# A graph-layer kernel: a pack's scatter two steps behind with more buffers, the list sum copied by VectorE, the block's messages added after the first pack's step

## The chip, the cores and the metric

One core of one Trainium2 chip. The metric is the device time of the kernel in microseconds, the median of its runs. TensorE, VectorE, ScalarE, GpSimd and SyncE each run a program of their own, and the programs meet at semaphores, all set by hand in this kernel. In the profile TensorE is PE (its weight loads PEld), VectorE DVE, ScalarE ACT, GpSimd POOL and SyncE SP.

## The reference

A message-passing layer on a graph of N = 12500 nodes with 128 features and E = 412500 edges, which come sorted by destination. An edge from `src` to `dst` with weight `w` gives a hidden vector, the hidden vectors are summed at `dst`, and a residual and a LayerNorm follow:

```
x_i = x[src] * w[:, None];  x_j = x[dst]
h   = relu(concat([x_i, x_j], 1) @ W1 + b1)
out = zeros(N, 128).at[dst].add(h @ W2 + b2)
x   = layernorm(x + out)
```

The kernel computes two tables once, A = x @ W1[:128] and B = x @ W1[128:] + b1, so that an edge needs relu(w * A[src] + B[dst]). W2 is applied to sums of hidden vectors, not to each edge.

## The kernel before, in words

The edges are cut in two kinds of work that run side by side through a main stretch of 35 bodies of 8 blocks.

A **block** is 1024 edges (8 tiles of 128). GpSimd gathers its rows of A from DRAM, eight indirect DMAs per block (L825), up to eight blocks ahead. TensorE spreads the block's window of B (`spread_window`, L1588), VectorE forms w * A + B (`pre_hidden`, L1157), ScalarE takes the ReLU (`hidden`, L957) and makes the one-hots for the spreads (`spread_one_hots`, L935 and L940), TensorE sums the edges by node (`sum_edges`, L1598) and applies W2 (`messages`, L1606 and L1607), and VectorE adds the messages to the running sums (`add_sums`, L1167). `sum_edges` of a block waits for `add_sums` of the block before.

A **list** is 3840 edges whose rows of A come without a gather from DRAM. There are 33 lists. Body k counts list k (ranks, digits and places of its edges into slots: `prepare_list` L1237 to L1280, `find_digits` L1285, `ranks_before` L1617, `find_places` L1294 to L1304, `place_loads` L1634), consumes list k - 1 and finishes list k - 2. Consuming goes over 13 **packs** of slots. For a pack q the engines do:
- SyncE loads the pack's rows of A (`load_pack`, L634, 768 KB, a ring of three) and its row of slot words (`load_row`, L626). The slot words go out to DRAM first, after the body's start (`read_slots` L1313, `turn_slots` L1652, `slot_turned` L1016, L695), and come back.
- VectorE makes the one-hots that spread A (`spread_kinds`, L1322, waits for the row), ScalarE those of B (`spread_slots`, L975 and L980).
- TensorE gathers B (`gather_b`, L1679), ScalarE copies it into `slot_hid` (`copy_b`, L988), TensorE gathers A (`gather_a`, L1665), which writes the one bank `a_ps` and so waits until VectorE has read the pack before.
- VectorE multiplies and adds (`add_slots`, L1340) and makes the scatter's one-hot (`hot_slots`, L1330), ScalarE takes the ReLU (`hidden_slots`, L994), TensorE scatters the pack into the list's sum (`scatter_slots`, L1688).

`pack_steps(i)` gives the pack steps j of block i: -2 in block 0, -1 and 0 in block 1, then two a block (1 and 2, 3 and 4, ...), and 11, 12 and 13 in block 7. In step j TensorE does `gather_b(j + 1)`, `scatter_slots(j - 1)`, `gather_a(j + 1)`; VectorE `add_slots(j)`, `hot_slots(j)`, `spread_kinds(j + 2)`; ScalarE `hidden_slots(j - 1)`, `copy_b(j + 1)`, `spread_slots(j + 2)`. "The first pack" of a block is the first of its steps.

The order within a block, before. TensorE: ranks, messages of the block before, window spread of the next block, first pack step, sum of edges, second pack step, placing. VectorE: digits, one-hots, `pre_hidden`, `add_sums`, (in block 0 of a body the finished list's sum, L1373), `find_places`, both pack steps. ScalarE: sums, ReLU, one-hots, both pack steps. At the start of a body ScalarE copies the finished list's sum out of PSUM (L1006) as soon as the last placing is done, and VectorE's `read_slots` waits for that copy, since both read bank 6. Bodies 3 to 32 are a loop with a branch back; the others stand unrolled.

Of the kernel before, what the change touches and what calls it, by code (L numbers as in the profile page):

```python
# [13 lines left out]
P = 128  # L14
# [15 lines left out]
SPARE = 11264  # L30
# [52 lines left out]
def gnn_kernel(nc, x, src, dst, edge_weight, W1, b1, W2, b2, out):  # L83
# [39 lines left out]
    with ExitStack() as ctx:  # L123
# [111 lines left out]
        slot_hot = in_list_room(2 * 512).rearrange("p (r j w) -> p r j w", r=2, j=4)  # L235
        slot_hid = in_list_room(3 * 512).rearrange("p (r j d) -> p r j d", r=3, j=4)
# [626 lines left out]
        def _(act):  # L863
# [119 lines left out]
            def copy_b(k, q):  # L983

                act.wait_ge(b_gathered, k * PACKS - PACKS + q + 1)
                hold(act, list_scattered, k * PACKS - PACKS + q - 2 if q >= 3 else k * PACKS - PACKS)
                n = pack_kinds(q)
                nc.scalar.copy(slot_hid[:, q % 3, 0:n, :], b_ps[:, 0:n, :]).then_inc(b_copied, 1)  # L988

            def hidden_slots(k, q):  # L990

                act.wait_ge(slot_z, k * PACKS - PACKS + q + 1)
                here = slot_hid[:, q % 3, 0:pack_kinds(q), :]
                nc.scalar.activation(here, here, ACT.Relu).then_inc(slot_hidden, 1)  # L994

            def body(k, counts, consumes, finishes):
                for i in range(TILES):
# [4 lines left out]
                    if finishes and i == 0:  # L1002
                        act.wait_ge(list_scattered, k * PACKS - PACKS)
                        act.wait_ge(loaded, (min(k, LISTS) if isinstance(k, int) else k) * SLICES)
                        hold(act, list_turned, k - 2)
                        nc.scalar.copy(list_sum[:, :], list_ps).then_inc(list_copied, 1)  # L1006
                        act.wait_ge(list_counted, k - 1)
                        act.sem_inc(go, 1)
                        nc.scalar.activation(list_diag[:, :], ident[:, :], ACT.Copy,
                                             scale=count_all[:, bass.ds(k + (STD - 2), 1)]).then_inc(list_diag_ready, 1)  # L1010
# [66 lines left out]
        def _(dve):  # L1077
# [230 lines left out]
            def read_slots(k):  # L1308

                dve.wait_ge(loaded, k * SLICES)  # L1310
                hold(dve, list_copied, k - 1)
# [14 lines left out]
            def hot_slots(k, q):  # L1326

                n = pack_kinds(q)
                hold(dve, list_scattered, k * PACKS - PACKS + q - 1 if q >= 2 else k * PACKS - PACKS)
                nc.vector.tensor_tensor(slot_hot[:, q % 2, 0:n, :], rank_ps.unsqueeze(1).broadcast_to((P, n, P)),  # L1330
                                        slot_meta[:, 1, 4 * q:4 * q + n].unsqueeze(2).broadcast_to((P, n, P)),
                                        ALU.is_equal).then_inc(hot_ready, 1)

            def add_slots(k, q):
# [3 lines left out]
                for j in range(pack_kinds(q)):  # L1338
                    here = slot_hid[:, q % 3, j, :]
# [4 lines left out]
            def body(k, counts, consumes, finishes):  # L1344
                for i in range(TILES):
# [6 lines left out]
                    if finishes and i == 0:  # L1352
                        dve.wait_ge(b_spread_ready, k * PACKS - PACKS)
# [10 lines left out]
                    pre_hidden(s, i)  # L1364
                    if not (isinstance(s, int) and s == 0):
# [15 lines left out]
                    if consumes:  # L1381
                        for j in pack_steps(i):
                            if 0 <= j < PACKS:
                                add_slots(k, j)
                                hot_slots(k, j)
                            if j + 2 < PACKS:
                                spread_kinds(k, j + 2)
# [121 lines left out]
        def _(pe):  # L1509
# [173 lines left out]
            def scatter_slots(k, q):  # L1683
# [3 lines left out]
                for j in range(pack_kinds(q)):  # L1687
                    last = nc.tensor.matmul(list_ps, slot_hid[:, q % 3, j, :], slot_hot[:, q % 2, j, :], start=False,  # L1688
# [39 lines left out]
            def pack_step(k, j):  # L1728
                if 0 <= j + 1 < PACKS:
                    gather_b(k, j + 1)  # L1730
                if 0 <= j - 1 < PACKS:
                    scatter_slots(k, j - 1)
                if 0 <= j + 1 < PACKS:
                    gather_a(k, j + 1)

# [63 lines left out]
```

## Time and profile before

| | |
|---|---|
| median of 3 runs | 3441.86 us (3438.69 to 3450.96) |
| the profiled execution | 3444.84 us |
| its span, first to last instruction | 3443.0 us |
| mean granted TensorE clock | 0.882 of full speed |
| busy: PE, DVE, POOL, ACT | 80%, 77%, 62%, 57% |
| DMA, mean over the span | 210 GB/s |

Busy shares are averages over the whole span. The main stretch is made of 35 like bodies, so one body read in order of time tells more: each engine's line gives a start, a duration, and the idle time before it with what ended that. Matmuls overlap in the pipeline, so for TensorE the distance from start to start is the cost of a group.

### The profile page before, as it was taken

The page shows a single profiled execution, that of the slowest core. Times are in us where ns is not written, and L with a number is a line of the kernel's source. Part 1 is how long each engine was busy: PE and PEld are TensorE (multiplying, and loading weights), DVE is VectorE, ACT ScalarE, POOL GpSimd, SP SyncE. Part 2 cuts the span into 40 slices and gives each one's busy share as a digit, 9 for nine tenths or more (in the row PEclk, how much of TensorE's full clock was granted, in tenths as well). Part 3 has the DMA queues.
Part 4 walks back from the last instruction along what each step waited for, and adds up shares of the span by engine and source line. Part 5 has one row for each costly group of instructions (what it writes and reads, how often), then busy time and mean ns, then how long its engine had stood idle before and what let it go on. Part 6 is the DMA issues. An engine that isn't in the chain of part 4 may idle for free.

```text
span 3443.0 us, 105807 instructions
## 1 busy us (share of the span) xinstructions
PE 2763.4 (80%) x33694; PEld 2557.2 (74%) x33694; DVE 2656.3 (77%) x8316; ACT 1976.5 (57%) x4275; POOL 2150.9 (62%) x2288
## 2 busy tenths in 40 slices
PE   6556888888888888888888888888888888888883
PEld 5445887777777887777777777877788777777782
DVE  3666887888788888888888887888888888887656
ACT  4544655555555665555555555555566555555556
POOL 3655666666666666666666666666666666666640
PEclk8756999999999999999999999999999999999975
DMA  8667877777777777877777777777777787777745
GB/s 264 205 173 211 222 219 212 212 206 218 212 214 212 215 214 220 225 217 213 209 206 217 209 213 205 217 210 216 212 219 210 222 222 216 212 211 204 223 107 149
DMA packets 941474, 722.40 MB, mean 210 GB/s; under 512 B 205674, under 2 KB 902248, under 8 KB 940961
## 3 DMA queue, kind: packets, MB, share of 16 engines
q1 hardware_dynamic: 867898, 563.59, 58.6%
q0 software_dynamic: 71680, 146.94, 15.7%
q8 instruction: 331, 5.42, 0.7%
q10 hardware_dynamic: 1383, 4.95, 0.4%
q14 instruction: 182, 1.49, 0.1%
HBM read 676.15 MB, written 39.00 MB: 208 GB/s over the span
## 4 chain that ended last, share of the span: by engine, by line
PE 45%; DVE 24%; issue 18%; ACT 6%; DMA 3%; DVEq 2%; SPq 1%; ACTq 0%; POOL 0%; POOLq 0%
PE bank L1665 13%; PE bank L1598 12%; DVE arrays L1157 7%; PE bank L1688 7%; DVE spare L1340 5%; PE bank L1679 3%; PE bank L1588 3%; PE bank L1634 2%; PE bank L1617 2%; ACT apart L935 2%; DVE spare L1330 2%; DVE arrays L1302 1%; DVE arrays L1294 1%; ACT spare L994 1%; PE bank L1607 1%
## 5 line engine op out<-in xcount | busy, mean ns | idle before, releaser
L825 POOL DMA_INDIRECT rows<-A_tab,src_now x2240 | 2132.7, 952 | 1123.6 <-issue 633.0
L1665 PE MATMUL bank<-spare,arrays 128*128 128x128 bf16 x9900 | 626.3, 220 | 43.7 <-DVE spare L1340 41.2
L1665 PEld LDWEIGHTS bank<-spare,arrays 128*128 128x128 bf16 x9900 | 581.5, 98 | 66.9 <-issue 64.3
L1688 PE MATMUL bank<-spare 128*128 128x128 f32 x3300 | 458.5, 283 | 213.0 <-ACT spare L994 211.0
L1598 PE MATMUL bank<-arrays 128*128 128x64 f32 x4480 | 628.0, 300 | 0.9 <-DVE sumT L1167 0.5
L1598 PEld LDWEIGHTS bank<-arrays 128*128 128x128 f32 x4480 | 599.5, 215 | 10.3 <-issue 9.8
L1157 DVE SCALAR_TENSOR_TENSOR arrays<-rows,meta_now,bank 128x128 f32<-128x128 f32 x2240 | 601.4, 342 | 3.8 <-PE bank L1588 3.8
L988 ACT COPY spare<-bank 128x512 f32<-128x512 f32 (+1 forms) x429 | 240.1, 560 | 602.6 <-PE bank L1679 587.6
L1340 DVE SCALAR_TENSOR_TENSOR spare<-bank,spare 128x128 f32<-128x128 f32 x1650 | 464.4, 343 | 154.7 <-PE bank L1665 144.4
L1688 PEld LDWEIGHTS bank<-spare 128*128 128x128 f32 x3300 | 399.7, 192 | 242.2 <-issue 234.3
L957 ACT ACTIVATE arrays<-arrays 128x1024 f32<-128x1024 f32 x280 | 295.9, 1057 | 372.7 <-DVE arrays L1157 362.1
L1679 PE MATMUL bank<-spare,arrays 128*128 128x128 bf16 x4950 | 364.3, 223 | 0.0
L1588 PE MATMUL bank<-b_part,spread 64*128 64x128 bf16 x6720 | 280.9, 240 | 67.7 <-DVE arrays L1157 54.0
L1679 PEld LDWEIGHTS bank<-spare,arrays 128*128 128x128 bf16 x4950 | 310.1, 101 | 26.1 <-issue 4.3
L975 ACT ACTIVATE arrays<-arrays,lane 128x512 bf16<-128x512 bf16 (+1 forms) x429 | 302.6, 705 | 18.5 <-DMA arrays<-slot_tab 18.5
L1297 DVE TENSOR_TENSOR spare<-spare,bank 128x1000 bf16<-128x1000 bf16 (+1 forms) x264 | 296.7, 1124 | 0.0
L1588 PEld LDWEIGHTS bank<-b_part,spread 64*128 64x128 bf16 x6720 | 227.9, 106 | 92.6 <-issue 61.9
L994 ACT ACTIVATE spare<-spare 128x512 f32<-128x512 f32 (+1 forms) x429 | 257.5, 600 | 58.9 <-DVE spare L1340 58.9
L1322 DVE TENSOR_SCALAR arrays<-arrays,lane 128x512 bf16<-128x512 bf16 (+1 forms) x858 | 269.2, 357 | 19.5 <-DMA arrays<-slot_tab 19.5
L1330 DVE TENSOR_TENSOR spare<-bank,spare 128x512 f32<-128x512 f32 (+1 forms) x429 | 283.4, 661 | 0.0
L980 ACT ACTIVATE arrays<-arrays 128x512 bf16<-128x512 bf16 (+1 forms) x429 | 263.3, 614 | 13.6
L1167 DVE TENSOR_TENSOR sumT<-sumT,bank 128x64 f32 x280 | 61.8, 221 | 226.5 <-PE bank L1607 214.6
(156 smaller groups left out, 3292.9 us busy)
## 6 DMA issues: line engine op xcount, KB each, us to landing
spare<-A_tab SPq DMA_DIRECT2D x396, 768.0 KB
arrays<-slot_tab SPq DMA_DIRECT2D x396, 256.0 KB
rows<-A_tab,src_now POOLq DMA_INDIRECT x2240
at_row<-at_tab SPq DMA_DIRECT2D x560, 64.0 KB
b_part<-B_tab SPq DMA_DIRECT2D x560, 48.0 KB
spare<-A_tab SPq DMA_DIRECT2D x66, 192.0 KB
B_tab<-arrays SPq DMA_DIRECT2D x24, 384.0 KB, 2.8
A_tab<-spare SPq DMA_DIRECT2D x24, 384.0 KB, 2.8
```

Of the source, the lines that this page charges most:

```text
L825: nc.gpsimd.indirect_dma_start(out=rows[:, slot, t, :], out_offset=None, in_=A_tab, in_offset=bass.IndirectOffsetOnAxis(ap=src_now[:, slot ...
L957: nc.scalar.activation(here, here, ACT.Relu).then_inc(hid_ready, 1)
L975: nc.scalar.activation(b_apart[:, 0:n], slot_row[:, q % 4, 1, 0:n], ACT.Square, bias=lane[:, 2:3]).then_inc(b_apart_ready, 1)
L1157: last = nc.vector.scalar_tensor_tensor(out=hid[:, slot % 2, t, :], in0=rows[:, slot, t, :], scalar=meta_now[:, slot % RING, 1, t:t + 1], ...
L1297: nc.vector.tensor_tensor(load[:, i % 2, 0:n, :, :], digits[:, i * SLICE:i * SLICE + n, :].unsqueeze(3).broadcast_to((P, n, KINDS, WORDS)) ...
L1330: nc.vector.tensor_tensor(slot_hot[:, q % 2, 0:n, :], rank_ps.unsqueeze(1).broadcast_to((P, n, P)), slot_meta[:, 1, 4 * q:4 * q + n].unsqu ...
L1340: last = nc.vector.scalar_tensor_tensor(out=here, in0=a_ps[:, j, :], scalar=slot_w[:, 4 * q + j:4 * q + j + 1], in1=here, op0=ALU.mult, op ...
L1588: last = nc.tensor.matmul(pre_ps[:, h * HALF + i, :], spread[half, slot % 2, i, :], b_part[half, slot, part, :], start=(part == 0), stop=( ...
L1598: last = nc.tensor.matmul(win_ps[:, 0:WINDOW], hid[:, slot % 2, t, :], onehot[:, slot, t, :], start=(t == 0), stop=(t == TILES - 1))
L1665: last = nc.tensor.matmul(a_ps[:, j, :], a_spread[:, q % 2, c, j * P:(j + 1) * P], a_pack[:, q % 3, 2 * j + c, part, :], start=(c == 0 and ...
L1679: last = nc.tensor.matmul(b_ps[:, j, :], b_spread[:, q % 2, j * P:(j + 1) * P], b_list[:, part, :], start=(part == 0), stop=(part == 2))
L1688: last = nc.tensor.matmul(list_ps, slot_hid[:, q % 3, j, :], slot_hot[:, q % 2, j, :], start=False, stop=False, skip_group_check=True)
```

## The change

- The ring of `slot_hid` (the packs' hidden vectors) grows from 3 to 4 and that of `slot_hot` (the scatter's one-hots) from 2 to 3 buffers; `SPARE`, the room they lie in, grows with them.
- TensorE scatters pack j - 2 in step j instead of j - 1. The last step does packs 11 and 12.
- The list sum is copied by VectorE behind `read_slots`, not by ScalarE; `read_slots` no longer waits for that copy.
- VectorE does the first pack step of a block between `pre_hidden` and `add_sums`; the other steps stay at the block's end.

```diff
-SPARE = 11264
+SPARE = 12288
-        slot_hot = in_list_room(2 * 512).rearrange("p (r j w) -> p r j w", r=2, j=4)
-        slot_hid = in_list_room(3 * 512).rearrange("p (r j d) -> p r j d", r=3, j=4)
+        slot_hot = in_list_room(3 * 512).rearrange("p (r j w) -> p r j w", r=3, j=4)
+        slot_hid = in_list_room(4 * 512).rearrange("p (r j d) -> p r j d", r=4, j=4)
...
@@ ScalarE, copy_b and body
-                hold(act, list_scattered, k * PACKS - PACKS + q - 2 if q >= 3 else k * PACKS - PACKS)
+                hold(act, list_scattered, k * PACKS - PACKS + q - 3 if q >= 4 else k * PACKS - PACKS)
...
                     if finishes and i == 0:
-                        act.wait_ge(list_scattered, k * PACKS - PACKS)
-                        act.wait_ge(loaded, (min(k, LISTS) if isinstance(k, int) else k) * SLICES)
-                        hold(act, list_turned, k - 2)
-                        nc.scalar.copy(list_sum[:, :], list_ps).then_inc(list_copied, 1)
...
@@ VectorE, read_slots, hot_slots and body
-                hold(dve, list_copied, k - 1)
...
-                hold(dve, list_scattered, k * PACKS - PACKS + q - 1 if q >= 2 else k * PACKS - PACKS)
+                hold(dve, list_scattered, k * PACKS - PACKS + q - 2 if q >= 3 else k * PACKS - PACKS)
...
                     if finishes and i == 0:
+                        dve.wait_ge(list_scattered, k * PACKS - PACKS)
+                        dve.wait_ge(loaded, (min(k, LISTS) if isinstance(k, int) else k) * SLICES)
+                        hold(dve, list_turned, k - 2)
+                        nc.vector.tensor_copy(list_sum[:, :], list_ps).then_inc(list_copied, 1)
...
                     pre_hidden(s, i)
+                    stepped = list(pack_steps(i)) if consumes else []
+                    for j in stepped[:1]:
+                        pack_step(k, j)
                     if not (isinstance(s, int) and s == 0):
                         add_sums(s - 1)
...
-                    if consumes:
-                        for j in pack_steps(i):
-                            if 0 <= j < PACKS:
-                                add_slots(k, j)
-                                hot_slots(k, j)
-                            if j + 2 < PACKS:
-                                spread_kinds(k, j + 2)
+                    for j in stepped[1:]:
+                        pack_step(k, j)
+
+            def pack_step(k, j):
+                if 0 <= j < PACKS:
+                    add_slots(k, j)
+                    hot_slots(k, j)
+                if j + 2 < PACKS:
+                    spread_kinds(k, j + 2)
...
@@ TensorE, pack_step
                 if 0 <= j + 1 < PACKS:
                     gather_b(k, j + 1)
-                if 0 <= j - 1 < PACKS:
-                    scatter_slots(k, j - 1)
+                if 0 <= j - 2 < PACKS:
+                    scatter_slots(k, j - 2)
                 if 0 <= j + 1 < PACKS:
                     gather_a(k, j + 1)
+                if j - 2 == PACKS - 2:
+                    scatter_slots(k, PACKS - 1)
```

The indices `q % 3` and `q % 2` of the two rings become `q % 4` and `q % 3` throughout.

## Rows read from the trace of the kernel before

**Rows 1.** The page's costliest groups: line, engine, operation; busy, mean ns; idle before, releaser.
```profile
L825 POOL DMA_INDIRECT rows<-A_tab,src_now x2240 | 2132.7, 952 | 1123.6 <-issue 633.0
```
**Rows 2.** List of waits, whole span: total us, times, longest.
```profile
DVE sumT L1167 <- PE bank L1607: 214.6, 221, 5.6
PE bank L1688 <- ACT spare L994: 211.0, 196, 1.6
...
DVE spare L1267 <- issue: 99.3, 29, 4.2
```
**Rows 3.** Busy time by stretch: blocks 2 to 6 of one body.
```profile
core 0: us, PE busy (x) PEld busy (x) DVE busy (x) ACT busy (x) POOL busy (x), PEclk, DMA share, GB/s
2055.12:2112.68 57.56, 50.87 (x705) 48.35 (x707) 49.48 (x145) 37.93 (x81) 38.14 (x41) 1.00 0.79 220
```
**Rows 4.** Order of time, TensorE, a two-pack block: start, us, operation, count, idle.
```profile
2078.15 0.84 PE L1588 MATMUL bank<-b_part,spread 64*128 64x128 bf16 x24
2078.93 0.87 PE L1679 MATMUL bank<-spare,arrays 128*128 128x128 bf16 x12
2080.78 1.13 PE L1688 MATMUL bank<-spare 128*128 128x128 f32 x8 [0.98 <-ACT spare L994]
2082.13 1.50 PE L1665 MATMUL bank<-spare,arrays 128*128 128x128 bf16 x24 [0.22 <-DVE spare L1340]
2083.47 1.95 PE L1598 MATMUL bank<-arrays 128*128 128x64 f32 x16
2085.25 0.85 PE L1679 MATMUL bank<-spare,arrays 128*128 128x128 bf16 x12
2085.94 1.11 PE L1688 MATMUL bank<-spare 128*128 128x128 f32 x8
2086.89 1.50 PE L1665 MATMUL bank<-spare,arrays 128*128 128x128 bf16 x24
...
2089.09 0.35 PE L1606 MATMUL bank<-win_sum,w_sb 128*128 128x64 f32 x2
```
**Rows 5.** Order of time, VectorE, the same block.
```profile
2078.35 0.22 DVE L1167 TENSOR_TENSOR sumT<-sumT,bank 128x64 f32 x1 [0.95 <-PE bank L1607]
...
2080.87 1.12 DVE L1340 SCALAR_TENSOR_TENSOR spare<-bank,spare 128x128 f32<-128x128 f32 x4
...
2083.67 1.13 DVE L1340 SCALAR_TENSOR_TENSOR spare<-bank,spare 128x128 f32<-128x128 f32 x4 [0.56 <-PE bank L1665]
...
2086.70 2.15 DVE L1157 SCALAR_TENSOR_TENSOR arrays<-rows,meta_now,bank 128x128 f32<-128x128 f32 x8
2089.80 0.22 DVE L1167 TENSOR_TENSOR sumT<-sumT,bank 128x64 f32 x1 [0.95 <-PE bank L1607]
```
**Rows 6.** Order of time, ScalarE, the same block.
```profile
2077.44 1.06 ACT L957 ACTIVATE arrays<-arrays 128x1024 f32<-128x1024 f32 x1 [0.43 <-DVE arrays L1157]
...
2080.02 0.61 ACT L994 ACTIVATE spare<-spare 128x512 f32<-128x512 f32 x1
```
**Rows 7.** Order of time, TensorE, ScalarE, VectorE, the start of the same body.
```profile
2027.85 0.38 PE L1634 MATMUL bank<-spare 128*128 128x250 bf16 x2
...
2039.44 3.67 PE L1598 MATMUL bank<-arrays 128*128 128x64 f32 x16
...
2028.34 0.27 ACT L1006 COPY spare<-bank 128x128 f32<-128x128 f32 x1 [2.41 <-PE bank L1634]
...
2028.73 0.26 DVE L1313 COPY spare<-bank 128x100 f32<-128x100 f32 x1 [2.92 <-ACT spare L1006]
...
2033.82 0.19 DVE L1267 TENSOR_TENSOR spare<-spare 128x30 f32<-128x30 f32 x1 [3.17 <-issue]
...
2037.82 0.22 DVE L1167 TENSOR_TENSOR sumT<-sumT,bank 128x64 f32 x1
```
**Rows 8.** Order of time, issue of slot rows on SyncE's queue, and VectorE's wait.
```profile
2036.26 2.30 SPq L626 DMA_DIRECT2D arrays<-slot_tab  x4
...
3230.14 1.94 SPq L626 DMA_DIRECT2D arrays<-slot_tab  x4
...
3233.67 0.64 DVE L1322 TENSOR_SCALAR arrays<-arrays,lane 128x512 bf16<-128x512 bf16 x2 [6.54 <-DMA arrays<-slot_tab]
```

More of the change, by code:

```diff
@@ L985, in copy_b @@
                 act.wait_ge(b_gathered, k * PACKS - PACKS + q + 1)
-                hold(act, list_scattered, k * PACKS - PACKS + q - 2 if q >= 3 else k * PACKS - PACKS)
+                hold(act, list_scattered, k * PACKS - PACKS + q - 3 if q >= 4 else k * PACKS - PACKS)
                 n = pack_kinds(q)
-                nc.scalar.copy(slot_hid[:, q % 3, 0:n, :], b_ps[:, 0:n, :]).then_inc(b_copied, 1)
+                nc.scalar.copy(slot_hid[:, q % 4, 0:n, :], b_ps[:, 0:n, :]).then_inc(b_copied, 1)
             def hidden_slots(k, q):
                 act.wait_ge(slot_z, k * PACKS - PACKS + q + 1)
-                here = slot_hid[:, q % 3, 0:pack_kinds(q), :]
+                here = slot_hid[:, q % 4, 0:pack_kinds(q), :]
                 nc.scalar.activation(here, here, ACT.Relu).then_inc(slot_hidden, 1)
@@ L1328, in hot_slots @@
                 n = pack_kinds(q)
-                hold(dve, list_scattered, k * PACKS - PACKS + q - 1 if q >= 2 else k * PACKS - PACKS)
-                nc.vector.tensor_tensor(slot_hot[:, q % 2, 0:n, :], rank_ps.unsqueeze(1).broadcast_to((P, n, P)),
+                hold(dve, list_scattered, k * PACKS - PACKS + q - 2 if q >= 3 else k * PACKS - PACKS)
+                nc.vector.tensor_tensor(slot_hot[:, q % 3, 0:n, :], rank_ps.unsqueeze(1).broadcast_to((P, n, P)),
                                         slot_meta[:, 1, 4 * q:4 * q + n].unsqueeze(2).broadcast_to((P, n, P)),
@@ L1338, in add_slots @@
                 for j in range(pack_kinds(q)):
-                    here = slot_hid[:, q % 3, j, :]
+                    here = slot_hid[:, q % 4, j, :]
                     last = nc.vector.scalar_tensor_tensor(out=here, in0=a_ps[:, j, :], scalar=slot_w[:, 4 * q + j:4 * q + j + 1],
@@ L1687, in scatter_slots @@
                 for j in range(pack_kinds(q)):
-                    last = nc.tensor.matmul(list_ps, slot_hid[:, q % 3, j, :], slot_hot[:, q % 2, j, :], start=False,
+                    last = nc.tensor.matmul(list_ps, slot_hid[:, q % 4, j, :], slot_hot[:, q % 3, j, :], start=False,
                                             stop=False, skip_group_check=True)
```

## The prediction

> **What bounds the kernel now.** I read the page first, then the list of waits, then one body of the main stretch in order of time, engine by engine, and last the busy shares of that stretch. No engine is full in the page's shares, so the question is which order of waits sets the pace. The list of waits names two that matter and one that is a fixed toll: VectorE waits for TensorE's messages (221 times, 214.6 us), TensorE's scatter waits for ScalarE's ReLU (196 times, 211.0 us), and VectorE stands 29 times for some 3 us on "issue" in the middle of a list's preparation [rows 2]. Of the eight blocks of a body, five (blocks 2 to 6) carry two packs each and take 57.56 us together, 11.5 us each, with TensorE busy 50.87 and VectorE 49.48 of it at full clock [rows 3].
>
> In such a block the pace is one loop. TensorE goes from its first gather of A (2082.13) without a gap through the sum of edges, gather of B, scatter, second gather of A, placing and ranks to the messages at 2089.09: 6.96 us [rows 4]. VectorE adds the messages (2078.35 in the block before), places the slice, and does the first pack's multiply-add at 2080.87, and TensorE's gather at 2082.13, which overwrites the same bank, waits for it [rows 4, 5]. From the messages at 2077.64 (one period, 11.45, before 2089.09) to 2082.13 is 4.49. 6.96 + 4.49 = 11.45, exactly the distance of two adds of messages, 2078.35 to 2089.80 [rows 5]. A second loop runs close behind: end of the block's multiply-add, ScalarE's ReLU, two one-hot passes and then the previous pack's ReLU (2077.44 to 2080.02 and 0.61 more), scatter at 2080.78, gather, VectorE's second pack, next block's multiply-add [rows 4 to 6]. From 2080.78 to the gather 0.95 (as 2085.94 to 2086.89), the gather 1.50, from VectorE's second pack to the end of its next multiply-add 5.18 (2083.67 to 2088.85), and 3.34 to the next scatter (2077.44 to 2080.78): 10.97 us.
>
> **Work without waits.** TensorE: gather of B to scatter takes 1.85 us with the wait (2078.93 to 2080.78) and 0.69 without (2085.25 to 2085.94); scatter to gather of A 1.35 against 0.95. So 1.16 + 0.40 = 1.56 of 11.45 is waiting, and 9.89 is its own work [rows 4]. VectorE has idle stretches of 0.95 and 0.56, so 9.94 of work; start to start, where neighbours overlap a little, it is nearer 9.8 [rows 5]. GpSimd's gathers need 952 ns and mostly about 0.3 us of issue each: (2132.7 + 633.0) / 2240 is 1.23 us, 9.9 per block, 79 per body of eight [rows 1].
>
> **The change, part by part.**
>
> *First pack ahead of the messages.* VectorE now does the multiply-add of pack j0 right behind the block's own. Its A was gathered by the second gather of the block before (2075.44 in this pattern, 11.45 before 2086.89), so nothing is waited for. Counting from TensorE's window spread at 0: VectorE's pack ends at about 1.1, TensorE wants the bank at 0.78 + 0.69 + 0.95 = 2.42. The first loop is cut. What is queued behind the moved pack is the add of messages (now at about 2.3) and behind that TensorE's sum of edges, which needs the add's bank free and comes at 2.42 + 1.34 = 3.76 (1.34 is 2082.13 to 2083.47): 1.4 us of cover. If that cover went, each further microsecond would cost one.
>
> *Scatter two steps behind.* The scatter at 1.47 now takes a pack whose ReLU ended in the block before; the one at 6.23 takes a pack whose ReLU is done at about 3.2. Both waits of TensorE go, 1.56 us, and the second loop with them. The added buffers only make this order legal (VectorE's one-hot and ScalarE's copy now wait for the scatter three steps back, long done) and cost nothing. What is late next: TensorE itself at 9.89, VectorE at 9.8 to 9.9. ScalarE has the second pack's B copied 1 us before VectorE wants it, so it stays off the path. I take 9.9 us per block. In block 2 one scatter falls away besides, but VectorE's 9.9 holds there. Five blocks: 57.56 - 49.5 = 8.1 us less per body.
>
> *End of a body.* The last block now holds four scatters (packs 9 to 12) where it held three: 0.95 us more. Its waits ahead of the sum of edges go; if they are those of a steady block, 1.16 or 1.56, that is 0.2 to 0.6 less in all, and I take 0.4.
>
> *List sum on VectorE.* Now TensorE's last placing starts at 2027.85, ScalarE copies at 2028.34, VectorE reads the slots at 2028.73 [rows 7]. The hop over ScalarE (0.39) goes; VectorE takes on a copy, about 0.2 start to start, and two or three register operations. I count 0.1 less, with bounds of 0.4 less (all hidden) and 0.4 more (a copy at its full 0.27 and slow issue). VectorE's stall of 3.17 us before 2033.82 stays: it comes only in the 29 rounds entered by the loop's branch back, and the branch is still there [rows 2, 7]. The Trainium skill (VectorE: DVE Perf Modes, Specifications) places ScalarE nearer to PSUM and VectorE nearer to SBUF, a rule against this move; the rows show 0.27 us for ScalarE's copy of 128 columns and 0.26 for VectorE's of 100 from the same bank [rows 7]. By the rule I would count the hop as no gain, 3 us more over the kernel; by the rows, what I wrote.
>
> *A step that is moved into a new wait.* The pack's step also issues the spread of pack j0 + 2, and in block 0 of a body the only step is that spread for pack 0. It needs slot row 0 from DRAM and now stands ahead of the add of messages. The rows are issued at 2036.26 [rows 8]. Only the last body shows a landing: issued 3230.14, VectorE released at 3233.67, 3.53 us later [rows 8]. So in the usual body row 0 lands at 2039.8, while VectorE reaches the wait at the end of its multiply-add, at 2037.9 (the add at 2037.82 overlaps it) [rows 7]. It waits 1.9, spreads (0.6) and adds the messages (0.2); with handshakes TensorE's sum of edges starts near 2040.7 instead of 2039.44 [rows 7]. 1.2 us more per body, between 0 (rows land while something else holds) and 2.5 (VectorE's whole delay passes on).
>
> **Sum.** Per body with packs: -8.1 - 0.4 - 0.1 + 1.2 = -7.4 us. 33 lists: -244. The first bodies, whose rows come later, and the last, whose wait is 6.54 us, give back some 7: -237. Against the profiled execution's 3444.84 that is 3208; the median of the runs shown is 3 us lower: 3205.
>
> **The rivals.**
> *DMA takes the place of the waits.* The five blocks have a DMA share of 0.79 [rows 3]; squeezed to 49.5 us it is 0.92. Loads of packs are 768 KB and only three fit. If transfers stretch so that the share stays at 0.85, a block takes 10.7: 4 us of each body go, 3337. For it: bursts. Against: no pack load ends a wait in the steady blocks now. The Trainium skill (DMA: Bandwidth & Descriptors, Bandwidth) puts the HBM limit of a core near 358 GB/s; the rows give 220, which becomes 256, so by that page this rival fails.
> *The second loop stays* because some step of ScalarE is still one too late: a block takes 10.97, five save 2.7, the body 2.0: 3376. Against: I find each needed ReLU at least 2 us early.
> *More is gained:* row 0 is there in time or VectorE's delay is hidden: 3165.
> *The change does nothing measurable* (VectorE's waits move to the gathers, 1.5 us each): 3440.
> *Slower: TensorE loses its clock in the fuller blocks.* The level in the five blocks is 1.00, that is 2.4 GHz [rows 3]. In block 0, after TensorE has stood for most of 7 us, the same 16 matmuls of the sum of edges take 3.67 us instead of 1.95, the 1.2 GHz level [rows 4, 7]. A two-pack block at 1.2 GHz would need 9.89 x 1.88 = 18.6, 8.7 more. The new wait in block 0 lengthens TensorE's pause there; if that let the low level last one block longer per body, 8.7 would eat the 7.4 gained: about +1.3 x 33, 3485. It decides from 0.85 of a block per body. Against: block 0 has TensorE working again on both sides of the wait, and it would be some 1.2 us longer, not 9.
>
> **How the numbers follow.** Forecast (3175 to 3240) 0.61; DMA 0.12; second loop 0.10; more gained 0.08; nothing 0.04; slower 0.05. The range takes in the forecast, the larger gain and the DMA case: 3150 to 3340, 0.81. A change of 0.5% is about the least a measurement here can tell. Faster 0.91, same 0.04, slower 0.05.
>
> **What would show it.** Right: adds of messages 9.9 us apart in the two-pack blocks; no wait of the scatter for ReLU nor of the first gather for VectorE; VectorE idle about 2 us before the first spread of a body, by the slot rows' DMA; the 3 us on issue still there 29 times. Wrong: an idle stretch before a gather ended by a pack's load (DMA), blocks near 11 (second loop), or more than the present share of the low clock. The forecast fails most easily where several near-full engines must mesh: TensorE 9.89, VectorE 9.9 and GpSimd 9.9 leave each other no slack.

## The result: 3346.05 us, 2.9% faster, less than half of what was forecast

The changed kernel takes 3346.05 us (median of 4 runs, 3324.80 to 3348.14); the kernel before, run beside it, 3440.28 (4 runs, 3431.69 to 3450.96). The ratio is 0.9711, with a 95% interval from 0.9663 to 0.9759. The forecast was 3205 with a range from 3150 to 3340: the sign was right, the size was not, and the time lies outside the range.

The head of the page of the kernel after: span, busy time by engine, then the granted clock and the DMA share in 40 slices.

```profile
span 3346.3 us, 105746 instructions
PE 2751.8 (82%) x33694; PEld 2586.9 (77%) x33694; DVE 2634.2 (79%) x8349; ACT 1966.2 (59%) x4242; POOL 2149.6 (64%) x2288
PEclk8756888889998988888888888889998888888965
DMA  8666888888788888887878787878787888877835
L825 POOL DMA_INDIRECT rows<-A_tab,src_now x2240 | 2131.8, 952 | 1028.4 <-issue 639.7
```

The last line answers to [rows 1]: GpSimd's gathers are busy for the same time, and it only waits less. No engine is full here either, so the list of waits comes next (us in total, times, longest). It answers to [rows 2].

```profile
POOL rows L825 <- DMA src_now<-col_src: 357.6, 136, 24.4
...
DVE arrays L1317 <- DMA arrays<-slot_tab: 226.1, 33, 13.2
PE bank L1602 <- DVE sumT L1163: 209.2, 33, 13.1
...
DVE arrays L1142 <- DMA b_part<-B_tab: 53.6, 42, 9.2
...
DVE sumT L1163 <- PE bank L1611: 30.0, 10, 5.6
```

The two pacing waits of [rows 2] are all but gone: VectorE's for the messages fell from 214.6 us to 30.0, and the scatter's for ScalarE's ReLU is not in the list. VectorE's stall on "issue" at what was line 1267 is gone too, which the forecast had said would stay. In their place stands a new pair, once per body: VectorE waits for slot row 0 (line 1317, the spread that the change put ahead of the add of messages), and TensorE's sum of edges (line 1602) waits for VectorE's add (line 1163). 226.1 us over 33 bodies is 6.9 us each.

One body in order of time: VectorE from the read of the slots (line 1308) to the add, then TensorE's sum of edges, then the issues on SyncE's queue; the last figure of a line is idle time ahead of it and what ended it. It answers to [rows 7].

```profile
1789.56 0.26 DVE L1308 COPY spare<-bank 128x100 f32<-128x100 f32 x1 [3.02 <-PE bank L1638]
...
1791.59 0.18 DVE L1263 TENSOR_TENSOR spare<-spare 128x30 f32<-128x30 f32 x1
...
1793.51 2.15 DVE L1153 SCALAR_TENSOR_TENSOR arrays<-rows,meta_now,bank 128x128 f32<-128x128 f32 x8
1802.02 0.62 DVE L1317 TENSOR_SCALAR arrays<-arrays,lane 128x512 bf16<-128x512 bf16 x2 [6.37 <-DMA arrays<-slot_tab]
1802.93 0.22 DVE L1163 TENSOR_TENSOR sumT<-sumT,bank 128x64 f32 x1 [0.29 <-issue]
...
1803.29 3.65 PE L1602 MATMUL bank<-arrays 128*128 128x64 f32 x16 [6.03 <-DVE sumT L1163]
...
1789.16 1.42 SPq L634 DMA_DIRECT2D spare<-A_tab  x2
1792.39 0.87 SPq L695 DMA_DIRECT2D slot_tab<-spare  x2
1798.31 2.53 SPq L626 DMA_DIRECT2D arrays<-slot_tab  x4
```

The three SyncE lines at the end tell where the row is. The slots are stored at 1792.39 (line 695), their landing lets the rows be issued at 1798.31 (line 626), 5.9 us later, and VectorE is released 3.7 us after that. Line 1263 is the instruction that stood 3.17 us on issue [rows 7]; now it runs 2.03 us after the read of the slots, without a gap.

**Where the time went, block by block.** I took the start of each block's window spread on TensorE (line 1588, after it 1592) and averaged the distance to the next one over bodies 4 to 31. The forecast's column is its own sum, put into the same intervals.

| interval | before | forecast | after |
|---|---|---|---|
| block 0 to 1 | 7.44 | 8.6 | 14.38 |
| 1 to 2 | 9.16 | 9.2 | 10.35 |
| 2 to 3, 3 to 4, 4 to 5 | 11.54, 11.45, 11.45 | 9.9 each | 9.74, 9.91, 9.90 |
| 5 to 6, 6 to 7 | 11.80, 11.28 | 9.9 each | 10.49, 10.17 |
| 7 to 0 | 17.71 | 17.2 | 13.80 |
| body, us | 91.83 | 84.4 | 88.74 |
| of it at TensorE's lower clock level | 15.6 | | 21.6 |

The body is 4.3 us longer than forecast, and 4.3 x 33 = 142 is the whole miss (3346 - 3205 = 141). It is made up of +5.8 in block 0, +1.2 in block 1, +0.7 in the five two-pack blocks and -3.4 at the end of the body. The two-pack blocks, whose loops were the heart of the forecast, came out as worked out; what failed stands in the main around the list's preparation.

Busy time by stretch (us, busy of PE, PEld, DVE, ACT, POOL with counts, granted clock, DMA share, GB/s): block 0 and block 1 of that body.

```profile
1795.80:1809.83 14.03, 7.62 (x53) 6.88 (x54) 6.64 (x19) 4.35 (x10) 10.60 (x12) 0.50 0.75 209
1809.83:1820.22 10.39, 10.20 (x125) 9.65 (x127) 8.27 (x26) 6.68 (x15) 6.62 (x7) 0.79 0.71 198
```

TensorE is busy 7.62 us of 14.03, all of it at 0.50 of full clock (the 1.2 GHz level), and the low level reaches into block 1.

### The profile page after: what moved, and what is told of

It is laid out like the page before. It is cut to its first block and busy times, and to the rows that moved or that the text cites. A ratio compares the mean times of both kernels' runs of the same rounds, so it can differ in the third digit from the quotient of the medians.

```text
span 3346.3 us, 105746 instructions
## 1 busy us (share of the span) xinstructions
PE 2751.8 (82%) x33694; PEld 2586.9 (77%) x33694; DVE 2634.2 (79%) x8349; ACT 1966.2 (59%) x4242; POOL 2149.6 (64%) x2288
## 5 line engine op out<-in xcount | busy, mean ns | idle before, releaser
L1669 PE MATMUL bank<-spare,arrays 128*128 128x128 bf16 x9900 | 647.7, 224 | 0.0
L1669 PEld LDWEIGHTS bank<-spare,arrays 128*128 128x128 bf16 x9900 | 611.5, 101 | 4.1
L1692 PE MATMUL bank<-spare 128*128 128x128 f32 x3300 | 450.2, 283 | 0.0
L1317 DVE TENSOR_SCALAR arrays<-arrays,lane 128x512 bf16<-128x512 bf16 (+1 forms) x858 | 268.6, 355 | 226.1 <-DMA arrays<-slot_tab 226.1
L1683 PE MATMUL bank<-spare,arrays 128*128 128x128 bf16 x4950 | 376.8, 227 | 2.3
L1592 PEld LDWEIGHTS bank<-b_part,spread 64*128 64x128 bf16 x6720 | 235.3, 107 | 158.1 <-issue 134.1
L1683 PEld LDWEIGHTS bank<-spare,arrays 128*128 128x128 bf16 x4950 | 316.4, 103 | 33.7 <-issue 6.5
L994 ACT ACTIVATE spare<-spare 128x512 f32<-128x512 f32 (+1 forms) x429 | 257.1, 599 | 10.1 <-DVE spare L1335 9.7
L1142 DVE TENSOR_TENSOR arrays<-bank,meta_now 128x512 f32<-128x512 f32 x280 | 190.9, 682 | 54.2 <-DMA b_part<-B_tab 53.6
```

What stands on the lines that cost most here:

```text
L1592: last = nc.tensor.matmul(pre_ps[:, h * HALF + i, :], spread[half, slot % 2, i, :], b_part[half, slot, part, :], start=(part == 0), stop=( ...
L1669: last = nc.tensor.matmul(a_ps[:, j, :], a_spread[:, q % 2, c, j * P:(j + 1) * P], a_pack[:, q % 3, 2 * j + c, part, :], start=(c == 0 and ...
L1683: last = nc.tensor.matmul(b_ps[:, j, :], b_spread[:, q % 2, j * P:(j + 1) * P], b_list[:, part, :], start=(part == 0), stop=(part == 2))
L1692: last = nc.tensor.matmul(list_ps, slot_hid[:, q % 4, j, :], slot_hot[:, q % 3, j, :], start=False, stop=False, skip_group_check=True)
```

## The experiments

Questions, in order: which of the three edits gives and takes; whether the spread of pack 0 ahead of the add is what costs 6 us; why VectorE's stall on issue is gone; and why the slot row takes so long. All times are medians; each ratio is to the kernel before, run on the same chip in the same group.

**1. The scatter two steps behind and the larger rings, alone.**

```
-                if 0 <= j - 1 < PACKS:
-                    scatter_slots(k, j - 1)
+                if 0 <= j - 2 < PACKS:
+                    scatter_slots(k, j - 2)
 ...
```

> The kernel before with the scatter two steps behind and the two rings grown, alone. Theory (the pace of a two-pack block was one loop of messages, add, slice, first pack, gather of A): that loop stays, so the blocks stay at 11.45 us, though the scatter's wait for ReLU goes; the whole within 15 us of before. VectorE's stall of 3 us on issue stays, as its code moved by nothing. Rival (the scatter's wait for ReLU was the pace): blocks near 10.3 us, about 190 us less in all.

3448.15 us, ratio 1.0026 (0.9994 to 1.0059). The two-pack blocks stayed at 11.45. The end of the body shrank from 17.71 to 15.93 us, but blocks 0 and 1 grew by 0.5 us each and block 2 by 0.8, so that the body stayed at 91.8. TensorE's waits for the ReLU went and the time did not: the first loop alone holds the pace, and VectorE's wait for the messages is still there.

```profile
DVE sumT L1167 <- PE bank L1607: 207.4, 205, 5.6
...
DVE spare L1267 <- issue: 30.1, 17, 2.5
```

The stall on issue, expected to stay, shrank to 30.1 us in 17 rounds, from 99.3 in 29 [rows 2], though the branch is where it was. That was the first sign that the branch does not fix its size.

**2. The copy of the list sum on VectorE, alone.**

```
-                        nc.scalar.copy(list_sum[:, :], list_ps).then_inc(list_copied, 1)
+                        nc.vector.tensor_copy(list_sum[:, :], list_ps).then_inc(list_copied, 1)
```

> The kernel before with the list sum copied by VectorE, alone. Theory (the body's start waits for the slot row from DRAM, and VectorE's stall of 3 us on issue ran beside it): the stall goes, as it did in the changed kernel, because VectorE's code has moved; VectorE then waits for the row at the end of block 0 instead, and all gains at most 1 us per body, 0 to 35 us in all. Rival (the stall was on the path by itself): 29 x 3.2 = about 95 us less.

3437.28 us, ratio 0.9994 (0.9975 to 1.0012): nothing that can be measured, and the forecast's 0.1 us per body would be no more. The expectation that the stall goes with the moved code fell. It only stands two instructions earlier in the list's steps (line 1260 here was line 1264 before):

```profile
DVE spare L1260 <- issue: 109.0, 29, 4.4
```

**3. The first pack ahead of the add of messages, alone.**

```
                     pre_hidden(s, i)
+                    stepped = list(pack_steps(i)) if consumes else []
+                    for j in stepped[:1]:
+                        pack_step(k, j)
                     if not (isinstance(s, int) and s == 0):
                         add_sums(s - 1)
```

> The kernel before with the first pack step ahead of the add of messages, alone (block 0's included). Theory: the first loop is cut and the second one (ReLU, scatter, gather, pack) sets the blocks at 10.97 us, five of them 2.7 us less per body; VectorE's stall stays and the wait for the slot row before the add of messages is 2 us, costing 1 to 3 us per body: 0 to 60 us less in all. Rival (the moved pack alone brings the whole gain): blocks at 9.9 us.

3473.25 us (2 runs), ratio 1.0100 (1.0049 to 1.0151): 1% slower, where 0 to 60 us less was expected. The middle blocks fell from 11.45 to 11.02 to 11.09 us, which is the second loop that the forecast put at 10.97. Against that stands block 0, from 7.44 to 9.59, with the wait for slot row 0 in all 33 bodies, and 3.5 us more per body at the lower clock level (19.1 against 15.6). This part of the change by itself loses, by block 0. In the other blocks it gains what lies between two loops of nearly the same length, and only both cuts together show what either is worth.

```profile
PE bank L1693 <- ACT spare L994: 212.6, 198, 1.6
...
DVE spare L1267 <- issue: 94.8, 29, 3.8
DVE arrays L1322 <- DMA arrays<-slot_tab: 85.4, 33, 12.7
```

**4. The kernel after, with block 0's step left at the end of the block.**

```
-                    for j in stepped[:1]:
+                    early = 0 if i == 0 else 1
+                    for j in stepped[:early]:
                         pack_step(k, j)
 ...
-                    for j in stepped[1:]:
+                    for j in stepped[early:]:
                         pack_step(k, j)
```

> The changed kernel, but block 0's step (the spread of pack 0, which waits for the slot row) stays at the block's end. Theory (this wait ahead of the add of messages holds TensorE's sum of edges for 6 us and lengthens the low clock): the first two intervals of a body fall from 14.2 to about 10.5 us together with a shorter low clock, 3 to 5 us per body, 100 to 160 us less than the changed kernel, near 3215. Rival (the row comes late anyway and sets the body's start wherever it is awaited): within 30 us of the changed kernel.

3209.44 us, ratio 0.9333 (0.9283 to 0.9383). One group of instructions, moved in one block of eight, is worth 137 us against the kernel after: the body went from 88.74 to 84.59 us, and block 0 from 14.38 to 10.60. VectorE still waits for the row, but now behind the add of messages, with TensorE's sum of edges already released:

```profile
DVE arrays L1317 <- DMA arrays<-slot_tab: 131.7, 33, 10.3
```

This is near the number of the forecast but not its working: blocks 0 and 1 are together 3.3 us longer than it had, and the end of the body is 3.5 shorter.

**5. The kernel before, with the first two pack loads issued behind the slot rows.** This tests what the stall on issue and the late row have in common.

```
-                            for q in range(2):
-                                load_pack(k, q, near)
                             sp.wait_ge(slots_copied, k)
 ...
                             for q in range(4):
                                 load_row(k, q)
+                            for q in range(2):
+                                load_pack(k, q, near)
```

> The kernel before, with the body's first two pack loads (768 KB each) issued behind the slot words' store and the first four slot rows, not ahead of them. Theory (VectorE's 3 us on issue at a body's start is an instruction fetch that stands behind those two loads on the DMA engines, and the slot words' trip to DRAM and back stands behind them too): the stall falls under 1 us, row 0 lands 3 us sooner against the body's start, and a body becomes 3 to 4.5 us shorter, 100 to 140 us in all, near 3320. Rival (the stall comes from where VectorE's code lies, or from the branch alone): the stall stays at 3.2 us and the whole is within 20 us of before.

3366.59 us, ratio 0.9779 (0.9755 to 0.9804). No instruction of any compute engine was touched, and two things moved. SyncE's queue in one body of the kernel before, the one of [rows 7, 8], and in one of this kernel:

```profile
2026.34 1.06 SPq L634 DMA_DIRECT2D spare<-A_tab  x2
2031.32 0.87 SPq L695 DMA_DIRECT2D slot_tab<-spare  x2
2036.26 2.30 SPq L626 DMA_DIRECT2D arrays<-slot_tab  x4
...
1987.28 0.87 SPq L693 DMA_DIRECT2D slot_tab<-spare  x2
1989.50 2.29 SPq L626 DMA_DIRECT2D arrays<-slot_tab  x4
1991.85 1.37 SPq L634 DMA_DIRECT2D spare<-A_tab  x2
```

From the store to the issue of the rows it is 2.2 us, where this body of the kernel before has 4.9 (4.7 in the mean) and the one of the kernel after 5.9. And VectorE's 3 us on issue is gone from the list of waits (29 rounds before). The end of the body fell from 17.71 to 14.35 us, and block 0 stayed (7.41). Block 1 gave back 1.0 (10.13); new in the list of waits are TensorE's for packs of A, 12.6 us in 17, and VectorE's for window loads grew from 13.4 us in 2 to 29.9 in 25. 72 us gained, against 100 to 140 expected.

**6. The kernel before, with the bytes of each pack load halved.** The list's values are then not the reference's: half of each pack's tile keeps an earlier pack. Only the first three loads of the first list and the short last pack of each list stay whole.

```
-                if q < PACKS - 1:
+                if q < PACKS - 1 and not (isinstance(k, int) and k == 1 and q < 3):
+                    sp.dma_start(a_pack[:, q % 3, 0:4, :, :].rearrange("p c k d -> p c (k d)"),
+                                 A3_rows[:, 8 * q:8 * q + 4, :]).then_inc(pack_loaded[q % 3], DMA)
+                elif q < PACKS - 1:
                     sp.dma_start(a_pack[:, q % 3, :, :, :].rearrange("p c k d -> p c (k d)"),
                                  A3_rows[:, 8 * q:8 * q + 8, :]).then_inc(pack_loaded[q % 3], DMA)
```

> The kernel before with only the halving of the pack loads' bytes (each 768 KB load brings its first 384 KB; the list's values are then not the reference's). Theory: what VectorE waits for on 'issue' is an instruction fetch that stands behind the first two pack loads in the DMA engines; with half their bytes in front the stall of 3.4 us falls to some 0.5 to 2 us in each of the 29 rounds, and the stores and rows of the slots get through sooner too. The two-pack blocks stay at 11.45 us (they are a loop of the engines), so the gain is 50 to 100 us, all at the end of a body and in its first block: 3340 to 3390. Rival: the stall has nothing to do with the pack loads' bytes; then it stays at 3.2 to 3.7 us in 29 rounds, and the time is 3410 to 3440.

3392.95 us, ratio 0.9842 (0.9816 to 0.9868), 3 us above the 3340 to 3390 expected, and the two-pack blocks at 11.45 as before. The stall (line 1270 is the line 1267 of before) fell into the range expected for it:

```profile
DVE spare L1270 <- issue: 57.0, 29, 3.1
```

So the stall is 3.4 us with whole loads ahead, 2.0 with half, and not in the list with none ahead (99.3 / 29, 57.0 / 29, experiment 5). What it waits for can be seen in the DMA view of the kernel before for the stall's last 2.5 us, 2031.5 to 2034:

```profile
DMA  9999999999997999997999999978996999888997
...
DMA packets 906, 0.83 MB, mean 330 GB/s; under 512 B 121, under 2 KB 848, under 8 KB 904
...
q14 instruction: 1, 0.01, 1.0%
```

The sixteen DMA engines are full (the first line has their busy share in tenths), and one packet of the instruction queue q14 comes through in that time. In the kernel before and in experiments 1, 2, 3 and 6, in every round stalled by more than 0.3 us, the waiting instruction starts 1.8 to 2.1 us after this packet, so the packet's arrival sets the stall. Against the read of the slots it comes at 3.2 us in the kernel before, in the mean of bodies 4 to 31, and at 1.8 with half loads. In experiment 1, where VectorE has already stood 3.8 us idle at the read and not 2.9, it comes at 1.0, and in the kernel after at the read itself, with the first pack load issued only 0.4 us ahead of it.

The Trainium skill (Runtime: NRT & Kernel Launch, Instruction fetch mechanics) says that a taken branch out of the loaded pages makes the engine wait for a DMA fetch. The trace agrees that the stall belongs to rounds entered by the branch, 29 of them. Its length is set by what lies ahead of the fetch.

**7. The kernel after, with the bytes of each pack load halved** (the same edit).

> The kernel after, in which each 768 KB load of a pack of A brings only its first half, 384 KB (the tile's other half keeps what an earlier pack left, so the list's values are not the reference's); all instructions, waits and their order stay. Theory: two causes, apart from each other. The slot row's way (issue of two stores, their landing, issue of four rows, landing) is latency, so the wait ahead of the add of messages in block 0 stays at over 4 us a body, and the first interval of a body stays over 12 us; only what SyncE and the window loads lose to a full DMA goes, some 1 to 1.5 us a body: 3295 to 3320 us. Rival: the row comes late because its packets stand behind the pack loads' bytes; then the wait falls to under 3 us a body, the first interval to under 11, and the time to 3200 to 3270.

3228.41 us, ratio 0.9380 (0.9337 to 0.9424): 118 us less than the kernel after, where my theory gave 26 to 51. The time lies in the rival's range (3200 to 3270); the wait, 4.4 us a body, and block 0, 11.87, lie between the two accounts:

```profile
DVE arrays L1320 <- DMA arrays<-slot_tab: 145.8, 33, 12.7
...
PE bank L1605 <- DVE sumT L1166: 123.0, 31, 12.6
```

From the store to the issue of the rows, in the mean of bodies 4 to 31: 6.2 us in the kernel after, 3.7 here, 2.1 to 2.2 wherever the packs stand behind (experiments 5, 8, 9, 10). The row's way is therefore some 2 us of latency for the store and 4 us of queue behind two pack loads, and then 3.7 us for the row itself. Blocks 5 and 6 came to 9.92 and 9.73, from 10.49 and 10.17.

**8. The kernel after with the two pack loads behind the rows** (the edit of 5).

> The changed kernel itself with the first two pack loads behind the first four slot rows. Theory: the wait for row 0 ahead of the add of messages falls from 6.4 us to about 2.5, so most of what block 0's step cost comes back: 3.5 to 5 us per body, 3190 to 3230. Rival as above: within 30 us of 3346.

3199.20 us, ratio 0.9309 (0.9275 to 0.9343), as expected. The wait for the row is 83.1 us in 33 bodies, 2.5 each, and block 0 takes 10.05. So the same code as the kernel after, with one of its causes taken away, gains what experiment 4 gains with the other. Neither "the spread was moved" nor "the row is late" is the cause by itself: the cost needs both.

**9. Both: block 0's step late, and the pack loads behind the rows.**

> The changed kernel with block 0's step at the block's end, and with the first two pack loads of a body issued behind the first four slot rows. Theory: VectorE no longer waits for row 0, which lands near 8.5 us after the slots are read instead of 12.4, and the first block of a body falls from 10.6 to about 7.5 us; 3 to 4 us per body less than with block 0's step late alone (3209): 3075 to 3110. Rival (row 0 is late by the chain of TensorE, ScalarE and store, not by the loads): within 30 us of 3209.

3188.72 us, ratio 0.9267 (0.9248 to 0.9286): short of the 3075 to 3110 expected. Block 0 fell to 7.42 us, as it should. But the other blocks stood at 10.1, and block 5 took 11.65:

```profile
DVE arrays L1142 <- DMA b_part<-B_tab: 144.4, 106, 9.6
```

The window loads now end a wait in 106 blocks, 144.4 us in all, against 53.6 us in 42 in the kernel after. Here waits for DMA do take the place of the others, as the forecast's rival had it.

**10. The same, with the next list's words loaded in block 6 instead of 4.**

```
-                    if i == 4 and counts and not beyond(k + 1, LISTS):
+                    if i == 6 and counts and not beyond(k + 1, LISTS):
```

> As the second of these, and the next list's words (3 small loads of 120-byte rows) are fetched in block 6 instead of block 4. Theory (in blocks 3 to 6 the DMA engines are full, SyncE stands up to 2.7 us in issuing, and VectorE's one-hots of blocks 6 and 7 wait for their loads, 1 us per body): 10 to 30 us less than the second. Rival (the pack loads alone fill the queue): the same within 10 us.

3141.38 us, ratio 0.9125 (0.9088 to 0.9161): 47 us less than 9, more than the 10 to 30 expected. Block 5 fell from 11.65 to 10.31 us; the window waits are 97.0 us in 87. SyncE's queue shows how these come about, here in one block of this kernel:

```profile
1875.00 1.65 SPq L589 DMA_DIRECT2D src_now<-col_src  x1
1876.85 0.37 SPq L593 DMA_DIRECT2D meta_now<-col_meta  x1
1877.41 1.16 SPq L600 DMA_DIRECT2D at_row<-at_tab  x2
1879.56 1.13 SPq L610 DMA_DIRECT2D b_part<-B_tab  x2
```

The src load is 4 KB, and its issue takes SyncE 1.65 us; its median over this kernel is 2.25 us (2.27 in experiment 9), in the kernel before 0.35. The window load is issued last and leaves with that delay.

**11. The halved loads in the kernel of experiment 4.**

> The same halved loads in the kernel that keeps block 0's step of the list at the block's end (3209 us with whole loads). Theory: with half the bytes the issue of the src load on SyncE falls from over 2 us back to about 0.4, the one-hots wait for no window load (37.5 us in 36 waits before), and the fifth to seventh intervals of 9.9, 10.3 and 9.95 us come to 9.8 to 9.9; 0.5 to 1.5 us a body, 3160 to 3190 us. Rival: the queue's bytes are not the limit, the intervals stay and the time stays at 3200 to 3215.

3085.67 us, ratio 0.8972 (0.8926 to 0.9018): 124 us less than with whole loads, where 20 to 50 were expected. The median issue of the src load is back at 0.35 us (1.01 with whole loads), the window waits are down to 12.1 us in 2, and blocks 5 and 6 take 9.95 and 9.73: that part is as the theory had it. What I had left out is again block 0, from 10.60 to 7.98 us, since the row comes 3 us sooner (wait 131.7 us to 46.6).

**12. Experiment 10, with SyncE issuing the window load first and the src load last.**

```
+                    if not beyond(s + 3, STD):
+                        load_window(s + 3, (i + 3) % RING)
+                        load_meta(s + 3, (i + 3) % RING)
+                        load_at(s + 3, (i + 3) % RING)
                     if not beyond(s + ROWS_RING - 1, STD) and not (isinstance(s, int) and s == 0):
                         load_src(s + ROWS_RING - 1, (i + ROWS_RING - 1) % ROWS_RING)
-                    if not beyond(s + 3, STD):
-                        load_meta(s + 3, (i + 3) % RING)
-                        load_at(s + 3, (i + 3) % RING)
-                        load_window(s + 3, (i + 3) % RING)
```

> The fastest kernel so far (block 0's step late, first two pack loads behind the rows, next list's words in block 6: 3141 us) with SyncE issuing a block's window load first, then words and positions, and the src load last, where the src load was first. Theory: the window load leaves 2 to 4 us earlier, the one-hots' waits for it (97.0 us in 87) fall under 40, and the time by 10 to 40 us: 3100 to 3131. Rival: the window loads wait in the DMA engines behind the pack's bytes wherever they are issued; waits and time stay (3130 to 3150), or GpSimd now waits for its src words, and the time grows.

3108.78 us, ratio 0.9020 (0.8967 to 0.9074): 33 us less than 10, within the expectation, and the fastest of the kernels here that compute the reference.

```profile
POOL rows L825 <- DMA src_now<-col_src: 133.5, 105, 26.6
...
DVE arrays L1142 <- DMA at_row<-at_tab: 41.2, 42, 1.9
DVE arrays L1142 <- DMA b_part<-B_tab: 12.1, 2, 9.1
```

The window waits are gone but for 12.1 us, the positions' loads end 41.2 us of waits instead, and GpSimd waits for its src words no longer than before (133.5 us; 132.4 in experiment 10). The slow issue did not vanish; it moved to what now comes first behind a pack load. The src load's median fell from 2.25 us to 0.43, and that of the first of the two DMAs of a window load rose from 0.47 to 1.35:

```profile
1835.18 1.34 SPq L634 DMA_DIRECT2D spare<-A_tab  x2
1837.70 3.98 SPq L610 DMA_DIRECT2D b_part<-B_tab  x2
1841.87 0.45 SPq L593 DMA_DIRECT2D meta_now<-col_meta  x1
```

The intervals of the main kernels in us, as in the table above:

| kernel | 0 to 1 | 1 to 2 | 5 to 6 | 6 to 7 | 7 to 0 | body | low clock |
|---|---|---|---|---|---|---|---|
| before | 7.44 | 9.16 | 11.80 | 11.28 | 17.71 | 91.83 | 15.6 |
| after | 14.38 | 10.35 | 10.49 | 10.17 | 13.80 | 88.74 | 21.6 |
| 4, step 0 late | 10.60 | 10.47 | 10.34 | 9.95 | 13.68 | 84.59 | 17.7 |
| 7, after, half loads | 11.87 | 10.68 | 9.92 | 9.73 | 13.60 | 85.32 | 20.2 |
| 8, after, packs later | 10.05 | 10.15 | 10.56 | 10.14 | 13.69 | 84.33 | 16.2 |
| 9, both | 7.42 | 10.85 | 11.65 | 10.36 | 13.65 | 84.21 | 13.2 |
| 12, window first | 7.45 | 10.74 | 9.95 | 9.81 | 13.69 | 81.46 | 12.4 |

## Why the prediction was right and wrong

**Pace of the two-pack blocks: right.** Two loops, 11.45 and 10.97, and behind them the engines' own work at 9.9. Experiment 1 leaves the first (11.45), experiment 3 the second (11.02 to 11.09), and with both cut the blocks come to 9.90. The five intervals sum to 50.2 us against 49.5.

**End of the body and list copy: small terms.** The copy alone moves nothing measurable (experiment 2). The two terms, 0.5 us together, fit a comparison of two kernels without the stall: the end of the body is 14.35 us in experiment 5 and 13.80 in the kernel after. SyncE's order of loads differs between the two as well.

**"VectorE's stall of 3.17 us stays": wrong.** The rows showed that it comes only in rounds entered by the branch, and I took that for its whole cause. Its length is a queue: the fetch stands behind two pack loads (experiments 5 and 6). In the mean of bodies 4 to 31 the kernel before issues the first of them 2.4 us ahead of the read of the slots, the changed kernel 0.4, and the stall vanishes. Of these 2.0 us, 0.8 come from the read, which is 7.4 us behind block 7's window spread where it was 8.2, and 1.2 from SyncE, which issues the load later. Why SyncE does stays open: a fuller DMA is not enough, since with half loads (experiment 7) it is still 1.0 us later than in the kernel before. The missing stall gave 3.4 us at the end of the body, and block 0 took it back at once, since VectorE merely reaches the missing row 3 us earlier. Where the row comes sooner too (experiment 5), block 0 does not grow. By this account the stall was cover for the row's way, not a cost of its own; taking it away alone was not tried.

**"It waits 1.9 us, 1.2 more per body (0 to 2.5)": the term that was mis-sized.** It measured 6.9 us of wait and 6.9 more in block 0. The place, the mechanism and the waiting instructions were right. The size was the difference of two times which I took from the kernel before, and the change moved both: VectorE came 3.1 us earlier (no stall), and the rows were issued 9.3 us after the read of the slots where I had 7.5. The bound of 2.5 was my own "VectorE's whole delay", not a bound on the row's landing. Both moves go back, at least in part, to the pack loads that SyncE issued later. From the first pack load's issue to that of the rows it is 10.1 us in the kernel before and 9.7 in the kernel after (9.8 to 10.5 in experiments 1 to 4, 7.2 and 7.9 with half loads), so the store lands some 10 us behind the pack load whenever it is issued itself: the loads that left 2.0 us later, against the read, let the fetch through and held up the rows by 1.6. Experiment 4 takes the wait away from TensorE's path (-137 us), experiment 8 most of its length (-147 us).

**DMA takes the place of the waits (a rival, 0.12): in part right.** At a DMA share of 0.91 to 0.94 blocks 2 to 4 of the body shown take 9.7 to 9.9 us, and in experiment 10, at 1.00 to 1.04 in the mean, they take 10.0; only blocks 5 and 6 lose, 1.0 us per body (10.49 + 10.17 against 9.92 + 9.73 with half loads). But I looked for DMA only as bandwidth that stretches a block. It acted as latency, on a store, a row and an instruction fetch that stand in line behind 1.5 MB: half loads give back 118 us, most of it in block 0. The Trainium skill's 358 GB/s (DMA: Bandwidth & Descriptors, Bandwidth), by which this rival was to fail, is no measure of this. This stretch of the kernel after, block 5 and 1 us of block 6, shows 281 GB/s with the engines full:

```profile
1850.00:1861.00 11.00, 10.91 (x169) 10.52 (x170) 10.97 (x34) 8.46 (x18) 7.25 (x9) 1.00 1.02 281
```

**Lower clock (a rival, 0.05): happened in small.** The low level lasts 21.6 us of a body instead of 15.6. Among the kernels with the change's end of body it follows the length of block 0: 21.6, 17.7, 16.2, 13.2 and 12.4 us with block 0 at 14.38, 10.60, 10.05, 7.42 and 7.45. The kernel before has 15.6 with a block 0 of 7.44, since 6.6 us of it lie in its longer end of body, against 2.8 in the kernel after. Most of the added time is TensorE's pause itself, in which the clock costs nothing. Block 1's 1.2 us more go with it in the kernel after, but block 1 is also long in experiments 9 and 12, where pack 0 comes late; how its growth divides was not tried.

**More gained (0.08): not by the change itself.** It had needed row 0 to be there in time; that takes a change in the order of SyncE's loads (experiments 9 to 12).

## What to carry to other kernels

Where a moved instruction meets a wait for a DMA, work out anew both when the engine comes and when the data comes in the changed kernel; a difference of two times of the old one holds for neither. Before a short transfer on which a chain hangs (a store read back, a row, a list), look at what large loads were issued ahead of it: with 1.5 MB in front the store's 2 us became 5 to 6, and moving two issues behind it gained 2.2% without touching a compute engine. When two loops are nearly equal, expect a cut of one alone to give nothing (the shorter) or the difference of the two (the longer), and test them together.

## What the runs showed of the hardware

- Instruction fetches share the DMA engines with the kernel's loads: VectorE's stall behind the loop's branch was 3.4 us with two 768 KB loads ahead of it, 2.0 with two of 384 KB, and not in the list of waits with the loads behind. The stalled instruction started 1.8 to 2.1 us after the fetch's packet.
- The issue of a DMA on SyncE is not a constant: the same 4 KB load took 0.35 us in the median in the kernel before, 1.13 in the kernel after, 2.25 in experiment 10, and 0.35 again in the kernel after with half the pack loads' bytes. When it was moved behind the window load, that one took the delay (experiment 12).
- The granted clock of TensorE stays at 0.50 throughout block 0 whether it takes 7.4 or 14 us. Against experiment 9, block 0 is longer by 2.6, 3.2 and 7.0 us in experiments 8 and 4 and the kernel after, and the low level lasts longer by 3.0, 4.5 and 8.4.
